# Causal attention: query blocks in ascending order, query and key stacks loaded by two transfers in three chunks, stored parts kept in the result's buffer

**Trace summary.** How to read it: one execution, slowest core, us unless ns; L and a number is a source line. 1 busy time by engine, 2 the same in 40 slices (tenths; PEclk the granted TensorE clock), 3 DMA queues, 4 the chain that set the end, 5 groups by cost and what they waited for, 6 DMA issues and landing times. The chain is left out here.

```text
span 2563.6 us, 37118 instructions
## 1 busy us (share of the span) xinstructions
PE 2267.8 (88%) x14607; PEld 1287.5 (50%) x14607; DVE 1053.4 (41%) x1954; ACT 1529.4 (60%) x2135; POOL 614.8 (24%) x524
## 2 busy tenths in 40 slices
PE   8679999999999999988786779997698999739998
PEld 4412333233332332338574668886355555429997
DVE  5300111011110210126567446654587777465664
ACT  4468999999999999983321145543232222115554
POOL 0000000000000000000334347764244344343443
PEclk9879999999999999999898889999799999859999
DMA  5421011001100100004001046563200000133442
GB/s 203 152 69 32 25 26 38 14 25 32 32 25 14 43 21 1 1 6 156 21 25 66 9 130 158 136 175 45 66 17 17 33 17 17 47 116 71 123 119 30
DMA packets 125134, 150.96 MB, mean 59 GB/s; under 512 B 27704, under 2 KB 89656, under 8 KB 124952
## 3 DMA queue, kind: packets, MB, share of 16 engines
q1 hardware_dynamic: 104848, 120.34, 14.9%
q0 software_dynamic: 19968, 27.96, 6.3%
q10 hardware_dynamic: 136, 0.20, 0.0%
HBM read 98.79 MB, written 49.18 MB: 58 GB/s over the span
## 5 line engine op out<-in xcount | busy, mean ns | idle before, releaser
L578 ACT ACTIVATE att_ring<-att_scores 128x1024 f32<-128x1024 f32 (+1 forms) x1088 | 977.3, 1213 | 41.5 <-PE att_scores L634 41.0
L653 PE MATMUL att_psO<-att_ring,values_vall 128*17 128x512 f32 (+3 forms) x4608 | 568.5, 571 | 0.5 <-DVE att_ring L588 0.5
L634 PE MATMUL att_scores<-att_qs,att_ks 49*128 49x512 f32 (+3 forms) x2304 | 482.6, 469 | 38.1 <-DMA att_qs<-qparts_dram 37.5
L634 PEld LDWEIGHTS att_scores<-att_qs,att_ks 49*128 49x128 f32 x2304 | 207.2, 186 | 577.1 <-ACT att_ring L578 500.5
L588 DVE TENSOR_TENSOR att_ring<-att_ring,const_tri 128x512 f32<-128x512 f32 x128 | 88.4, 691 | 887.2 <-ACT att_ring L578 882.8
L1046 POOL COPY out_os<-first_o 128x1024 f32<-128x1024 f32 x8 | 8.2, 1035 | 1063.3 <-POOLq L899 1035.9
L653 PEld LDWEIGHTS att_psO<-att_ring,values_vall 128*17 128x17 f32 x4608 | 80.0, 96 | 144.8 <-issue 123.2
L2039 POOL TENSOR_TENSOR lin_spread<-lin_qsT,const_head 128x1024 f32<-128x1024 f32 x64 | 120.2, 1900 | 73.0 <-issue 36.5
L2351 PE MATMUL lin_psA<-lin_spread,lin_kexp 128*128 128x512 f32 x256 | 131.5, 641 | 4.8 <-POOL lin_spread L2039 1.2
L1813 POOL DMA_INDIRECT acc_dram<-rt_y,rt_to x64 | 110.7, 1730 | 79.7 <-DVE rt_y L1892 65.1
L44 PE MATMUL moe_psY<-moe_w,moe_hid 128*128 128x256 f32 x960 | 125.8, 286 | 2.2 <-DVE moe_hid L2759 2.2
(11 more groups left out here) (354 smaller groups left out, 3132.0 us busy)
## 6 DMA issues: line engine op xcount, KB each, us to landing
experts_w<-L_ffn_w SPq DMA_DIRECT2D x16, 1024.0 KB, 7.1
att_ks<-kparts_dram SPq DMA_DIRECT2D x384, 32.0 KB, 1.8
att_qs<-qparts_dram SPq DMA_DIRECT2D x384, 32.0 KB, 1.8
qparts_dram<-qkv_part SPq DMA_DIRECT2D x16, 512.0 KB, 3.7
kparts_dram<-qkv_part SPq DMA_DIRECT2D x16, 512.0 KB, 4.4
first_o<-L_ffn_Wg SPq DMA_DIRECT2D x16, 512.0 KB, 3.8
first_o<-L_ffn_Wu SPq DMA_DIRECT2D x16, 512.0 KB, 4.8
first_o<-L_ffn_Wd SPq DMA_DIRECT2D x16, 512.0 KB, 6.3
```

Source lines behind the costliest of these rows:

```text
L578: nc.scalar.activation(dst, src, ACT.Exp).then_inc(p_ok, 1)
L634: ins = t.matmul(scores[step % BUFS][:, c % 2, at:at + width(i)], ks[c // 2][half:half + SROWS + 1, kt * P:(kt + 1) * P], qs[c // 2][half: ...
L653: ins = t.matmul(psO[b % 2][32 * c:32 * c + D + 1, GW - w:], vall[:, kt, QUAD * g + c, :], slot(i)[:, place_of(i, c):place_of(i, c) + w], ...
```

**Timings so far.**

| What | Value |
|---|---|
| device time, median of 3 | 2568.37 us |
| profiled execution, its own time | 2565.37 us |
| its span | 2563.6 us |
| ScalarE exp of the attention (line 578) | 977.3 us busy, 1088 instructions |
| TensorE values (line 653) | 568.5 us busy |
| TensorE scores (line 634) | 482.6 us busy |
| loads of key and query stacks | 384 transfers each, 32 KB each |
| stores of the parts | 32 transfers, 512 KB each |

**Reference program.**

```python
def _L0_attn_ref(query, key, value, in_proj_weight, out_proj_weight):
    b, t, e = query.shape                      # 1, 4096, 256; H = 16, D = 16
    qkv = jnp.einsum('bte,fe->btf', query, in_proj_weight).reshape(b, t, 3, H, D)
    q = jnp.transpose(qkv[:, :, 0], (0, 2, 1, 3))
    k = jnp.transpose(qkv[:, :, 1], (0, 2, 1, 3))
    v = jnp.transpose(qkv[:, :, 2], (0, 2, 1, 3))
    q = q / math.sqrt(D)
    scores = jnp.einsum('bhqd,bhkd->bhqk', q, k)
    ...
    scores = jnp.where(causal[None, None], scores, jnp.float32(-jnp.inf))
    attn = jax.nn.softmax(scores, axis=-1)
    out = jnp.einsum('bhqk,bhkd->bhqd', attn, v)
    ...
x = x + _L0_attn_ref(_layernorm(x, axis=-1), ...)
```

**Patch.** Query blocks, and the key tiles off the diagonal, go in ascending order. The first stacks come in three chunks (query and key blocks 0 and 1, 2 and 3, 4 to 7). Two transfers, of 32 and 16 rows, fill one head's side of a stack, where three of 16 rows did. The first chunk is issued from two queues, the key side from ScalarE's, as are the rows of ones and of the shift. The parts have two buffers that lie in the place of the result `o`; nobody waits any longer for all stores at the end of `project_qkv`, since the loads of each chunk wait for the stores that they read. The bound is a weighted mean of the two squared lengths in place of the root of their product, so ScalarE has no part in it.

```diff
-SROWS = len(Q_PARTS) * D
+COPIES = len(Q_PARTS)
+SROWS = COPIES * D
+STORES = 2 * 2 * 16
+PIECES_OF = (((0, 2, 0), (2, 3, 0)), ((0, 1, 0), (1, 3, 0)))
 MROWS = SROWS + 2
 HALVES = (0, 64)
 STACKED = HALVES[1] + MROWS
@@ -139,7 +142,7 @@
...
-        part = [pool.sb(f"part{s}", [P, 2 * CH, GW], F32R) for s in range(2)]
...
                 for g in range(0, G):
                     sp.wait_ge(psQ_free, NB + NB * g + NB)
-                    for s in range(2):
+                    for n in range(2):
                         for w in range(2):
                             sp.dma_start(
-                                dst[w][s, :, bass.ds(g * GW, GW)].rearrange("(c p) t -> p c t", p=P),
-                                part[s][:, w * CH:(w + 1) * CH, :].bitcast(F32)).then_inc(stored, 16)
-                sp.wait_ge(stored, STORES * G)
...
                 def split(g):
 
-                    dve.wait_ge(stored, g * STORES)
+                    if g >= 2:
+                        dve.wait_ge(stored[g % 2], g // 2 * STORES)
                     for b in range(NB):
                         dve.wait_ge(high_ok, NB * g + b + 1)
-                        nc.vector.scalar_tensor_tensor(part[1][:, b, :], psQ[b][:, :], D ** -0.5 if b < CH else 1.0,
-                                                       part[0][:, b, :].bitcast(F32), ALU.mult, ALU.subtract).then_inc(psQ_free, 1)
+                        nc.vector.scalar_tensor_tensor(part[g % 2][1][:, b, :], psQ[b][:, :], D ** -0.5 if b < CH else 1.0,
+                                                       part[g % 2][0][:, b, :].bitcast(F32), ALU.mult, ALU.subtract).then_inc(psQ_free, 1)
...
                 def high(g):
-                    act.wait_ge(stored, g * STORES)
+                    if g >= 2:
+                        act.wait_ge(stored[g % 2], g // 2 * STORES)
                     act.wait_ge(psN_ok, g)
...
+CHUNKS = ((0, 2), (2, 4), (4, QB))
...
     units = []
-    for qb in reversed(range(QB)):
+    for qb in range(QB):
         units += [(qb, GT * qb + m) for m in range(GT)]
-        units += [(qb, kt) for kt in reversed(range(GT * qb))]
+        units += [(qb, kt) for kt in range(GT * qb)]
     return units
...
-BLOCKS = [(g, qb) for g in range(NG) for qb in reversed(range(QB))]
+BLOCKS = [(g, qb) for g in range(NG) for qb in range(QB)]
...
+        def wait_stored(eng, groups):
+
+            for u in range(2):
+                eng.wait_ge(stored[u], groups // 2 * STORES)
+
+        def shift_rows(eng, s):
+
+            eng.wait_ge(row_ok, 1)
+            for half in HALVES:
+                row = qs[s][half + SROWS:half + SROWS + 1, :].rearrange("o (g t) -> o g t", t=GW)
+                eng.dma_start(row.bitcast(F32), shift_row[:, :].bitcast(F32).unsqueeze(1).to_broadcast([1, G, GW])).then_inc(rows_in, 16)
+
+        def one_rows(eng, s):
+
+            eng.wait_ge(clear, CLEARED)
+            for half in HALVES:
+                rows = ks[s][half + SROWS:half + MROWS, :].rearrange("o (g t) -> o g t", t=GW)
+                eng.dma_start(rows.bitcast(F32), one_row[:, :].unsqueeze(1).to_broadcast([2, G, GW])).then_inc(ones_in, 16)
...
         def bounded_scalar(act):
-            act.wait_ge(row_ok, 1)
-            for s in range(NSTK):
-                for half in HALVES:
-                    row = qs[s][half + SROWS:half + SROWS + 1, :].rearrange("o (g t) -> o g t", t=GW)
-                    nc.scalar.dma_start(row.bitcast(F32), shift_row[:, :].bitcast(F32).unsqueeze(1).to_broadcast([1, G, GW])).then_inc(rows_in, 16)
-
+            shift_rows(nc.scalar, 0)
...
+                if b == 0:
+                    wait_stored(dve, G)
...
                 fresh = step == 0 or STEPS[step - 1][0] != i
-                if fresh and qb == QB - 1 and (kt == GT * qb or kt % GT == GT - 1 and kt < GT * qb):
-                    pe.wait_ge(block_in[kt // GT], BLOCK * (g + 1))
+                first, end = CHUNKS[chunk_of(qb)]
+                if fresh and qb == first and kt == GT * qb:
+                    pe.wait_ge(chunk_in[chunk_of(qb)], 2 * BLOCK * (1 + g * (end - first)))
...
         def bounded_sync(sp):
-            for b in range(len(BLOCKS) - QB):
-                g, qb = BLOCKS[b]
-                sp.wait_ge(psS_ok, LAST_STEP[FINAL_UNIT[b]] + 1)
-                load_block(sp, g + 1, qb)
+            for g in range(NG - 1):
+                for qb in range(QB):
+                    b = BLOCKS.index((g, qb))
+                    if qb < QB - 1:
+                        sp.wait_ge(psS_ok, LAST_STEP[FINAL_UNIT[b]] + 1)
+                        load_columns(sp, 0, g + 1, qb, qb + 1, chunk_in[chunk_of(qb)])
+                for kb in range(QB - 1):
+                    sp.wait_ge(psS_ok, LAST_STEP[UNITS.index((g, QB - 1, GT * kb + GT - 1))] + 1)
+                    load_columns(sp, 1, g + 1, kb, kb + 1, chunk_in[chunk_of(kb)])
+                for w in range(2):
+                    load_columns(sp, w, g + 1, QB - 1, QB, chunk_in[-1])
...
-        def load_block(sp, g, qb):
-
-            t0, t1 = qb * GW, (qb + 1) * GW
-            for dst, parts, order in ((ks, kparts, K_PARTS), (qs, qparts, Q_PARTS)):
-                for c in range(QUAD):
-                    h, half = QUAD * g + c, HALVES[c % 2]
-                    for n, part in enumerate(order):
-                        sp.dma_start(dst[c // 2][half + n * D:half + (n + 1) * D, t0:t1].bitcast(F32),
-                                     parts[part, h * D:(h + 1) * D, t0:t1]).then_inc(block_in[qb], 16)
+        def load_columns(sp, w, g, first, end, sem):
+
+            t0, t1 = first * GW, end * GW
+            for c in range(QUAD):
+                h, half = QUAD * g + c, HALVES[c % 2]
+                for a, b, part in PIECES_OF[w]:
+                    sp.dma_start((qs, ks)[w][c // 2][half + a * D:half + b * D, t0:t1].bitcast(F32),
+                                 stacks[w][part:part + b - a, h * D:(h + 1) * D, t0:t1]).then_inc(sem, 16)
...
             @block.sync
             def _(sp):
-                for qb in reversed(range(QB)):
-                    load_block(sp, 0, qb)
+                wait_stored(sp, CHUNKS[0][1])
+                load_columns(sp, 0, 0, *CHUNKS[0], chunk_in[0])
+                one_rows(sp, 1)
+                shift_rows(sp, 1)
+                for n, (first, end) in list(enumerate(CHUNKS))[1:]:
+                    wait_stored(sp, end)
+                    for w in range(2):
+                        load_columns(sp, w, 0, first, end, chunk_in[n])
                 choose(sp, bounded_sync, general_sync)
 
             @block.gpsimd
@@ -911,13 +950,9 @@
 
             @block.scalar
             def _(act):
-                act.wait_ge(clear, CLEARED)
-                for s in range(NSTK):
-                    for half in HALVES:
-                        rows = ks[s][half + SROWS:half + MROWS, :].rearrange("o (g t) -> o g t", t=GW)
-                        nc.scalar.dma_start(rows.bitcast(F32), one_row[:, :].unsqueeze(1).to_broadcast([2, G, GW])).then_inc(ones_in, 16)
-                act.wait_ge(product_ok, 1)
-                nc.scalar.activation(root[:, :], product[:, :], ACT.Sqrt).then_inc(root_ok, 1)
+                wait_stored(act, CHUNKS[0][1])
+                load_columns(act, 1, 0, *CHUNKS[0], chunk_in[0])
+                one_rows(nc.scalar, 0)
                 choose(act, bounded_scalar, general_scalar)
...
-                v.tensor_tensor(product[:, :], both[:, 0:1], both[:, 1:2], ALU.mult).then_inc(product_ok, 1)
+                v.tensor_scalar(rest[:, :], both[:, 1:2], 1.0 / (2 * EVEN), None, ALU.mult).then_inc(rest_ok, 1)
+                dve.wait_ge(rest_ok, 1)
+                v.scalar_tensor_tensor(product[:, :], both[:, 0:1], EVEN / 2, rest[:, :], ALU.mult, ALU.add).then_inc(product_ok, 1)
                 dve.wait_ge(product_ok, 1)
-                v.tensor_scalar(bounded[:, :], product[:, :], (LIMIT / SLACK) ** 2, None, ALU.is_le).then_inc(bound_ok, 1)
-                dve.wait_ge(root_ok, 1)
                 v.tensor_scalar(shift_row[:, :].rearrange("o (g t) -> o g t", t=P),
-                                k["ones"][0:1, :].unsqueeze(1).to_broadcast([1, GT, P]), root[:, :], -SLACK,
+                                k["ones"][0:1, :].unsqueeze(1).to_broadcast([1, GT, P]), product[:, :], -SLACK,
                                 ALU.mult, ALU.mult).then_inc(row_ok, 1)
+                v.tensor_scalar(bounded[:, :], product[:, :], LIMIT / SLACK, None, ALU.is_le).then_inc(bound_ok, 1)
...
+            stored = [pool.sem(f"stored{u}") for u in range(2)]
...
+                    part = [[o[:, NT // 4 * (2 * u + s):NT // 4 * (2 * u + s + 1), :].rearrange("p (b a) c -> p b (a c)", b=2 * CH).bitcast(F32R)
+                             for s in range(2)] for u in range(2)]
...
```

(53 more changed lines are left out.)

**Predicted.** The prediction took ScalarE's exp, busy 799.5 of 804 us, as the unchanged steady bound. Gains of 8.4 us at the start and 26.5 us in stalls sum to 35 us, so 2533 us, range 2525 to 2543 us.

**Outcome.** Change in run time: -0.54%.

The changed kernel takes 2554.99 us (median of five runs, 2552.72 to 2555.74) against 2568.37 us before (2567.63 to 2570.81): 13.4 us less, a ratio of 0.9946 with a 95% interval of 0.9931 to 0.9961. The profiled execution took 2552.72 us, its span is 2551.0 us. The gain was real but far from the 35 us that were forecast.

What follows compares the result with a forecast made beforehand.

Steps and rivals of the forecast that it cites:

- the 35 us that were forecast: Whole kernel: 8.4 us gained at the attention's start plus 26.5 us of ScalarE stalls, giving 2533 us; chance of faster 0.96.
- The stage opens at about 109 us: Attention's start: with two buffers and no wait for stores to land, first loads go out near 109 us, not 114.6 us.
- Sixteen loads and eight row transfers: Attention's start: 24 transfers take 11 us, about 2 us for the last landing, scores near 121.5 us, 8.4 us gained.
- The ascending order wins about 26.5 us of stalls: First group behind the start: about 30 us of ScalarE waits go, less 4 us for cold TensorE and short-block masks.
- The steady part: Attention from 260 us to 1064 us: ScalarE's exp is busy 799.5 of 804 us; same units in another order, unchanged.
- the shorter chain of the bound: Attention's start: the bound's shorter chain is hidden behind the loads, so no gain of its own is counted.
- The rival of transfers that cost by their bytes: Start 3 us later, plus 32 us of diagonal stalls against 30 us gained: 2573 us; chance of slower 0.015.
- stalls in the short diagonal blocks: Rival's second part: in each of 32 blocks the short diagonal units stall ScalarE by 1 us more.

**Why the prediction was wrong.**

The main cause of the outcome is the rate of the new loads. A 32-row transfer whose source is two separate blocks of 16 rows kept few DMA engines at work (share 0.18 at 63 GB/s from 118 to 142 us of the changed kernel), so the loads of the first chunk, 1.57 MB, were in only at 138.3 us and the small rows of ones and of the shift, queued behind them, at 142.5 us, though the stage had opened at 109.6 us. With three transfers of 16 rows in its place, and all else as changed, the loads were in at 124.8 us and the kernel took 2538.8 us in place of 2555.0 us; with two transfers and the two parts side by side in DRAM, 2539.3 us. About 16 us of the gain went there.

Point by point:

- *The stage opens at about 109 us, as nobody waits for the last stores.* Right: 109.6 us, against 114.6 us. The wait of 5.55 us for a store is gone.
- *Sixteen loads and eight row transfers at 0.45 us of issue each, 2 us to land, first scores near 121.5 us, 8.4 us gained.* This is the step that failed. The issue was near the forecast (12.4 us, all out at 122.0 us, where 11 us were forecast), but the price of a transfer was taken from its issue alone, with 2 us to land for the last. The 0.45 us held for 32 KB pieces, where the issue was the slower side: 24 of them in 11.1 us are 71 GB/s. The new ones carry 64 and 128 KB, and nothing in the profile of before said that they would move faster. They moved at 63 GB/s and were in 16.3 us after the last of the 24 issues, the rows 20.4 us after it. The first scores came at 142.5 us: 12.6 us lost, 21 us off. A second miss hides in the same step: with three transfers of 16 rows in place of two, the rows still landed 8.5 us after the last issue, and the first scores came at 131.4 us and not near 121.5 us.
- *The ascending order wins about 26.5 us of stalls.* Right in mechanism, and with the order alone put into the kernel before, also about right in size: 2543.6 us, 25.6 us less than the kernel before that it ran with; its profile shows 20.3 us fewer stalls behind the first exp (34.9 to 14.6 us). In the whole change these stalls fell by 21.6 us (34.9 to 13.3), since query block 2 waited 6.0 us for the second chunk, the low rate once more.
- *The steady part doesn't change, the shorter chain of the bound is hidden.* Right: 799.7 us of exp in 804 us, and the shift row is computed 1.7 us after the stage opens, long before anything can use it.
- *The range, 2525 to 2543 us.* It was too narrow: it had no room for a start that comes later than before. The rival of transfers that cost by their bytes was named, but with a start only 3 us later where it came 12.6 us later, and only together with stalls in the short diagonal blocks, which did not show: the order alone would then have gained next to nothing, and it gained 25.6 us.

The sum as measured: 12.6 us lost at the start and 21.6 us gained in stalls leave 9.0 us. The stage's end moved by 11.0 us and the median by 13.4 us. Of the 2.0 us between the first two, 1.2 us are exp time (976.1 us busy in place of 977.3 us) and about 1 us lies between the last exp and the next stage; what made either shorter was not followed up, nor were the 2.4 us behind the stage.

Why few engines? The Trainium skill, page "DMA: Bandwidth & Descriptors", section "Why a DMA increments its semaphore by 16 and not by 1", gives a rule: a transfer runs on the largest number of engines, up to 16, that divides the slowest dimension of both sides. The source of the 32-row load is 2 by 16 by the columns, which would make it two engines; with the parts side by side it is 32 rows, which would make it 16. The traces agree: share 0.18 against 0.83, and in the changed kernel exactly two packets were under way in 78% of the time from 118 to 142 us (2.9 on average, with 16-row pieces and rows among them). The same page puts one engine at about 27 GiB/s, so two at some 58 GB/s, an estimate from that figure; the trace has 63 GB/s, with the smaller pieces in it.

Some things stay open. With the loads spread, the first scores still came 21.9 us (three transfers) and 20.5 us (side by side) after the stage opened. The loads took 15.2 and 14.5 us of that and the rows behind them 6.6 and 5.9 us more. Why 0.2 MB of rows took so long to land is not shown, and spread loads with the rows ahead of them were not tried. With the slow loads, rows ahead of them gained nothing: the rows took so long to issue that the loads began 8 us later, and the kernel took 2561.0 us. Nor is it shown what held the spread loads at 142 GB/s while all engines were busy (share 1.04 from 116 to 120 us, with three transfers).

**What to carry to other kernels.**

Fewer, larger transfers save issue time only where the issue is the slower side: before merging transfers, work out the GB/s of the issue-bound pieces and ask what will set the rate of the merged one. Merge such that both sides have one long outer dimension, here by laying the two parts of a head side by side in DRAM (0.83 of the engines busy in place of 0.18, 16 us of a 2555 us kernel); here a second dimension of length 2 outside the rows cost more than the saved issues. Not merging at all did as well (2538.8 against 2539.3 us). Count the small transfers too that the first work waits for: behind large loads in the same queue they were the last to land. And when loads come in behind a computation, order the work such that the first block needs the fewest bytes: the ascending order alone was worth 25.6 us, while cutting the first chunk in two without a higher rate only moved the wait (2558.7 us).

**What the runs showed of the hardware.**

- The number of rises of a transfer's semaphore told how widely it was spread. Loads of 16 rows raised it 16 times, and so did loads of 32 rows with one stride; loads of 2 by 16 rows raised it 3 times, the rows of ones (2 rows) 3 times, the shift rows (8 pieces of one row) 9 times. While the 2 by 16 row loads ran, exactly two packets were under way in 78% of the time.
- A busy DMA share isn't a rate. The stores of 128 partitions ran at a share of 1.01 with 369 GB/s; the 16-row loads of 4 KB rows ran at a share of 1.04 with 142 GB/s. A 4 KB packet took 0.16 us (median) when two were under way and 0.43 to 0.48 us when sixteen were, so with eight times the engines the rate only rose from 63 to 142 GB/s.
- An issue takes longer when what was issued before moves slowly. Of the changed kernel's loads on SyncE's queue the first eight took 5.39 us to issue and the next eight 18.43 us; with the same number and sizes, but the parts side by side in DRAM, the same next eight took 6.75 us. SyncE's time for an issue can therefore be the sign of a slow transfer, not its cause.
- The shape of the stores matters in the same way. As eight heads by 16 rows by 512 columns, 256 KB each, they ran at a share of 0.51 with 178 GB/s (108 to 112 us), where the 512 KB stores of 128 rows ran at 1.01 with 369 GB/s. The last pair took 2.62 us to issue, where one 512 KB store took 1.25 us, and the next stage opened 5.5 us later, since SyncE was still issuing until 114.3 us, though nobody waited for them to land.
